# A twelve-sublayer decoder: last layer and VectorE's order redone, first rounding of the 8-bit weights on ScalarE

**Trace summary.** The page is one execution under the profiler, slowest core; times in us unless marked ns, Lnnn a source line. Parts: engine busy times, 40 slices in busy tenths (PEclk is TensorE's granted clock), DMA queues, the critical chain, the costliest instruction groups (busy, mean ns, idle before and its releaser), DMA issues.

```text
span 248.9 us, 4616 instructions; the slowest of 8 cores (241.1 to 248.9 us)
## 1 busy us (share of the span) xinstructions
PE 224.7 (90%) x1966; PEld 178.8 (72%) x1966; DVE 168.9 (68%) x348; ACT 68.3 (27%) x152; POOL 21.6 (9%) x37
## 2 busy tenths in 40 slices
PE   7899999999999997997859979989999997998695
PEld 6675566789778687975435957779999866963284
DVE  2528989889898889988995967352817388047711
ACT  2315256053213222723502012442112030601020
POOL 4103000000000000000003300000235000000000
PEclk9959999999999999999997999999999998589799
DMA  6999999799460000049100000700000000000000
GB/s 92 289 320 348 309 341 313 210 339 343 129 263 3 3 0 1 3 118 309 60 0 0 3 3 0 253 3 0 3 1 3 0 0 3 0 3 0 0 0 21
DMA packets 7769, 25.43 MB, mean 102 GB/s; under 512 B 1827, under 2 KB 5187, under 8 KB 6341
## 3 DMA queue, kind: packets, MB, share of 16 engines
q1 hardware_dynamic: 7750, 25.15, 32.1%
HBM read 25.02 MB, written 0.13 MB: 101 GB/s over the span
## 4 chain that ended last, share of the span: by engine, by line
PE 60%; DVE 28%; DMA 3%; ACT 3%; issue 2%; SPq 1%; POOL 1%; DVEq 0%; ACTq 0%
PE bank L278 58%; DMA w<-in_w0x 3%; DVE ng L1280 3%; DVE E L1637 2%; DVE o L1287 1%; SPq L1700 1%; DVE ng L1240 1%; POOL rstd L1645 1%; DVE mxraw L1328 1%; DVE mxraw L1338 1%; DVE h L1178 1%; PE bank L300 1%; DVE mxraw L1332 1%; DVE o L1511 1%; DVE mxw L1330 1%
## 5 line engine op out<-in xcount | busy, mean ns | idle before, releaser
L278 PE MATMUL bank<-identb 128*128 128x512 bf16 x111 | 30.1, 404 | 0.1
L1645 POOL TENSOR_TENSOR rstd<-ve,mhalf 128x1 f32<-128x1 f32 x12 | 6.6, 550 | 192.8 <-DVE ve L1173 192.8
L278 PE MATMUL bank<-hT,w 128*128 128x128 f32 x172 | 21.0, 279 | 2.0 <-ACT hT L939 1.4
L278 PEld LDWEIGHTS bank<-hT,w 128*128 128x128 f32 x172 | 19.8, 192 | 3.4 <-issue 1.9
L278 PEld LDWEIGHTS bank<-identb 128*128 128x128 bf16 x111 | 11.0, 104 | 12.4 <-issue 3.1
L939 ACT COPY hT<-bank 128x128 f32<-128x128 f32 x22 | 5.3, 269 | 51.4 <-PE bank L300 51.3
L278 PE MATMUL bank<-ident,mxraw 128*128 128x128 f32 x88 | 17.2, 278 | 1.3 <-DVE ng L1280 1.0
L278 PE MATMUL bank<-stepw,mxw 128*128 128x128 f32 x88 | 17.0, 275 | 0.0
L278 PE MATMUL bank<-nm,pick 128*128 128x128 f32 (+1 forms) x96 | 15.5, 310 | 0.4 <-DVE nm L1216 0.2
L278 PEld LDWEIGHTS bank<-ident,mxraw 128*128 128x128 f32 x88 | 13.7, 192 | 2.4 <-DVE ng L1280 1.3
L278 PEld LDWEIGHTS bank<-nm,pick 128*128 128x128 f32 x96 | 13.3, 213 | 2.0 <-DVE nm L1216 0.7
(11 more groups left out here) (273 smaller groups left out, 443.0 us busy)
## 6 DMA issues: line engine op xcount, KB each, us to landing
w2f<-in_w2f SPq DMA_DIRECT2D x1, 4104.0 KB, 18.6
mxraw<-in_mx SPq DMA_DIRECT2D x3, 1024.0 KB, 19.7
w0f<-in_w0f SPq DMA_DIRECT2D x3, 1024.0 KB, 14.6
w<-in_t SPq DMA_DIRECT2D x3, 768.0 KB, 6.6
w<-in_w SPq DMA_DIRECT2D x1, 2048.0 KB, 27.8
w0f<-in_w2f SPq DMA_DIRECT2D x1, 2048.0 KB, 8.9
mxraw<-in_ssm SPq DMA_DIRECT2D x1, 2048.0 KB, 12.3
w<-in_w SPq DMA_DIRECT2D x4, 256.0 KB, 5.5
```

Of the source, the lines that this page charges most:

```text
L278: return e.matmul(out, lhsT, rhs, start=start, stop=stop, skip_group_check=True)
L1645: e.tensor_tensor(rstd[:, :], ve[:, :], mhalf[:, :], ALU.pow).then_inc(*inc("rstd", L))
```

**Old kernel.**

- time, median of 3 runs: 249.69 us (249.08 to 250.0)
- the profiled execution: 250.73 us; span of its slowest core (7) 248.9 us
- spans of cores 0 to 7: 245.4, 246.9, 243.0, 245.9, 247.1, 241.1, 246.3, 248.9 us
- mean granted TensorE clock, cores 0 to 7: 0.972, 0.959, 0.979, 0.965, 0.959, 0.986, 0.958, 0.952
- busy, core 7: PE 90%, DVE 68%, ACT 27%, POOL 9%

**Reference program.**

```python
def qdq(x):                                    # layer 1 cross attention: 8-bit weights wq and wp, and its inputs
    s = jnp.maximum(jnp.max(jnp.abs(x), axis=-1, keepdims=True) / 127.0, 1e-08)
    return jnp.clip(jnp.round(x / s), -127.0, 127.0) * s
...
# layer 1 feed-forward: block-scaled weights and activations (blocks of 32)
q = jnp.round(x / scale) * scale
return jnp.clip(q, -max_norm, max_norm)
...
# layer 3 cross attention: k = v = context, q = the normed x
kv = jnp.einsum('bhil,bhjl->bijhl', k_, v_)
y = jnp.fft.irfft(jnp.fft.rfft(kv, n=2 * L) * kernel_f, n=2 * L)[..., :L]
out = y + kv * D[None, None, None, :, None]
out = jnp.einsum('bijhl,bhil->bjhl', out, q_)  # a sum over i, 8 terms
...
# layer 3 feed-forward: ternary weights w1, w3, w2
q = jnp.clip(jnp.round(w / s), -1.0, 1.0) * s
```

**Change tried.**

- Layer 1 attention: the key copy goes from VectorE to ScalarE. Of the two rounding operations on each half of the 8-bit weights, the first (scale, add a large constant) is done by ScalarE. The maximum of the second weight and some block maxima go into VectorE's waits for GpSimd and ScalarE; `normalise` comes before the second rounding operation. TensorE transposes the first 8-bit weight one step later.
- Layer 1 cross attention: half of the masks and zeroes of the score banks are set between the two passes, with 3 fillers.
- Block rounding (`mx_limit`): an operation that waited for the one before it changes places with the next.
- Layer 1 feed-forward: 8 and 15 fillers in place of 6 and 6 ahead of the gated activations' transposes.
- Layer 3 attention: VectorE rounds the third ternary weight after the maxima instead of before; two fillers ahead of the convolution matmuls.
- Layer 3 cross attention: VectorE only multiplies, in another order of the elements, and TensorE sums the 8 terms in PSUM with 16 matmuls in place of 4 operations (two reductions, two transposes); 6 fillers in place of 16.

```diff
         pick0 = sb("pick0", 16)
-        mhalf = sb("mhalf", 1)
+        mhalf, magic = sb("mhalf", 1), sb("magic", 1)
         spare = sb("spare", 5)
...
         PIECE = {"L1": 3, "L1x": 6}
-        FILL_DOWN = {"L1": 3, "L1x": 1, "L2": 7, "L3": 7, "L3x": 16}
+        FILL_DOWN = {"L1": 3, "L1x": 1, "L2": 7, "L3": 7, "L3x": 6}
...
                 for k in range(2):
+                    if k and L == "L1x":
+                        seed("L1x", (7,))
+                        warm(psum[7], 3)
+                        seed("L1x", range(4, 7))
                     for c in range(4):
...
                 elif L == "L3":
+                    warm(bk, 2)
                     conv(3, (0, 1))
...
                 softmax_values("L1")
-                q8_weight(0)
                 down("L1", "l1o", [("oT", "L1", c) for c in range(2)], oT, l1o)
...
                 mx_weight(5, range(2, 4))
-                seed("L1x")
+                seed("L1x", range(4))
                 scores("L1x", kTx)
...
                     bk = take(5 + half, "gqT", half)
-                    warm(bk, 6)
+                    warm(bk, (8, 15)[half])
                     if half == 0:
...
                 warm(psum[0], FILL_DOWN["L3x"])
-                w.wait_ge(*at("pd"))
                 for c in range(2):
-                    i = mm(bk[:, c * 128:c * 128 + 128], o[:, c * 128:c * 128 + 128], ident[:, :], stop=True)
+                    w.wait_ge(*at("pd", c, 1))
+                    for k in range(8):
+                        at_ = 1024 * c + 128 * k
+                        i = mm(bk[:, c * 128:c * 128 + 128], E[:, at_:at_ + 128], ident[:, :], stop=k == 7)
                 i.then_inc(*inc("down", "L3x"))
...
             mx_weight(4)
+            q8_weight(0)
             mx_weight(5, range(2))
...
+            def q8_weight_steps(n):
+
+                wt = (l1xq, l1xp)[n]
+                w.wait_ge(*at("rscale", "w", n))
+                for c in range(2):
+                    e.activation(wt[:, c, :], wt[:, c, :], ACT.Identity, bias=magic[:, :],
+                                 scale=q8s[:, 4 * n + 2 + c:4 * n + 3 + c]).then_inc(*inc("wsteps", n, c))
+
             def mx_weight(i):
...
             q_copy("L1", 1)
+            w.wait_ge(*at("kz", "L1"))
+            e.copy(kT[:, 0:512], psum[2][:, :]).then_inc(*inc("kT", "L1", sem="kTa"))
             v_copy("L1", 3)
...
             exps("L1")
+            q8_weight_steps(0)
+            mx_weight(4)
             q8_weight(0)
-            mx_weight(4)
             hT_copy("L1x")
...
             mx_weight(5)
+            q8_weight_steps(1)
             max_hi("L1x")
...
         def vector_program(e, w):
-            def norm(L, src, *ready):
+            def norm(L, src, *ready, meanwhile=None):
                 w.wait_ge(*at(*ready))
...
                 e.tensor_scalar(ve[:, :], mv[:, 1:2], EPS, None, ALU.add).then_inc(*inc("var", L))
-                if L == "L0x":
-                    split_k(0)
+                if meanwhile:
+                    meanwhile()
                 w.wait_ge(*at("rstd", L))
...
-            def norm_sum(L, b=3):
-
-                norm(L, psum[b][:, 0:256], "down", BEFORE[L])
+            def norm_sum(L, b=3, meanwhile=None):
+
+                norm(L, psum[b][:, 0:256], "down", BEFORE[L], meanwhile=meanwhile)
...
             def scale8(src, col, key, n=1):
+                amax8(src, col, key, n)
+                scales8(col, key, n)
+
+            def amax8(src, col, key, n=1):
                 e.tensor_reduce(q8s[:, col:col + n], src, AX, ALU.max, apply_absolute_value=True).then_inc(*inc("amax", *key))
+
+            def scales8(col, key, n=1):
                 w.wait_ge(*at("amax", *key))
...
-            def q8_weight_scale(n):
+            def q8_weight_amax(n):
                 w.wait_ge(*at("load", "w1x"))
-                scale8((l1xq, l1xp)[n], 4 * n, ("w", n), 2)
+                amax8((l1xq, l1xp)[n], 4 * n, ("w", n), 2)
...
                 for c in range(2):
-                    round8(wt[:, c, :], wt[:, c, :], q8s[:, 4 * n + c:4 * n + c + 1],
-                           q8s[:, 4 * n + 2 + c:4 * n + 3 + c], ("w", n, c)).then_inc(*inc("wdq", n))
+                    w.wait_ge(*at("wsteps", n, c))
+                    e.tensor_scalar(wt[:, c, :], wt[:, c, :], MAGIC, q8s[:, 4 * n + c:4 * n + c + 1], ALU.subtract, ALU.mult
+                                    ).then_inc(*inc("wdq", n))
...
                 e.tensor_scalar(c.bitcast(I32), src.bitcast(I32), EXPONENT, None, ALU.bitwise_and).then_inc(*inc("mxu", *key, 0))
-                w.wait_ge(*at("mxu", *key, 0))
                 e.scalar_tensor_tensor(out=u3, in0=a3, scalar=top, in1=s3, op0=ALU.mult, op1=ALU.min
                                        ).then_inc(*inc("mxu", *key, 1))
+                w.wait_ge(*at("mxu", *key, 0))
                 e.tensor_tensor(c3, c3, a3, ALU.max).then_inc(*inc("mxu", *key, 2))
...
             def l3x():
-                w.wait_ge(*at("hT", "L3x", 1))
                 w.wait_ge(*at("y", 3))
                 for c in range(2):
-                    pd = E[:, c * 1024:c * 1024 + 1024].rearrange("p (h j i) -> p h j i", h=H, j=8)
-                    l3x_products(e, c)
-                    w.wait_ge(*at("pq", c, 1))
-                    e.tensor_reduce(o[:, c * 128:c * 128 + 128].rearrange("p (h j) -> p h j", h=H), pd, AX, ALU.add
-                                    ).then_inc(*inc("pd"))
+                    y5 = y[:, :].rearrange("p (h c i j) -> p c h i j", c=2, i=8, j=8)
+                    pd = E[:, c * 1024:c * 1024 + 1024].rearrange("p (i h j) -> p h i j", i=8, h=H)
+                    qv = hT[:, c, :].rearrange("p (h i) -> p h i", h=H)
+                    w.wait_ge(*at("hT", "L3x", c))
+                    for half in range(2):
+                        t = slice(8 * half, 8 * half + 8)
+                        e.tensor_tensor(pd[:, t, :, :], y5[:, c, t, :, :], qv[:, t, :].unsqueeze(3).broadcast_to([128, 8, 8, 8]),
+                                        ALU.mult).then_inc(*inc("pd", c, half))
...
             e.tensor_tensor(x[:, :], x[:, :], psum[7][:, 0:256], ALU.add).then_inc(*inc("x", "L0"))
-            norm("L0x", x[:, :], "x", "L0")
+            norm("L0x", x[:, :], "x", "L0", meanwhile=lambda: split_k(0))
             l0x()
...
             l0x_out()
-            norm("L0F", x[:, :], "x", "L0x")
+            norm("L0F", x[:, :], "x", "L0x", meanwhile=lambda: mx_block_maxima(1, (0,)))
             for i in range(2, 4):
...
             gate(0, ("silu0", 0), ("gate0", 0, 1), 5, 512, ("gated0", 0))
-            mx_block_maxima(1, range(4))
+            mx_block_maxima(1, range(1, 4))
             mx_least(mxb[1][:, :], ("mxb", 1))
...
             mx_weight(4)
-            norm_sum("L1")
+            norm_sum("L1", meanwhile=lambda: mx_block_maxima(2, (0,)))
             for i in range(5, 7):
                 mx_weight(i)
-            k_copy("L1", 2)
-            mx_block_maxima(2, range(3))
             maxima("L1")
+            mx_block_maxima(2, (1,))
             max_lo("L1")
-            q8_weight_scale(0)
+            q8_weight_amax(0)
+            scales8(0, ("w", 0), 2)
+            mx_block_maxima(2, (2, 3))
+            normalise("L1")
             q8_weight(0)
-            mx_block_maxima(2, (3,))
             mx_least(mxb[0][:, :], ("mxb", 2))
-            q8_weight_scale(1)
-            normalise("L1")
-            norm_sum("L1x")
+            norm_sum("L1x", meanwhile=lambda: q8_weight_amax(1))
             w.wait_ge(*at("norm", "L1x"))
             q8(h[:, :], "q")
+            scales8(4, ("w", 1), 2)
             for i in range(7, 9):
...
             ternary(1)
-            ternary(2)
             maxima("L3")
             max_lo("L3")
+            ternary(2)
             normalise("L3")
...
-        def l3x_products(e, c):
-            y5 = y[:, :].rearrange("p (h c i j) -> p c h j i", c=2, i=8, j=8)
-            pd = E[:, c * 1024:c * 1024 + 1024].rearrange("p (h j i) -> p h j i", h=H, j=8)
-            qv = hT[:, c, :].rearrange("p (h i) -> p h i", h=H)
-            for half in range(2):
-                s = slice(8 * half, 8 * half + 8)
-                e.tensor_tensor(pd[:, s, :, :], y5[:, c, s, :, :], qv[:, s, :].unsqueeze(2).broadcast_to([128, 8, 8, 8]),
-                                ALU.mult).then_inc(*inc("pq", c, half))
```

More of the change, by code:

```diff
@@ L1647, in gpsimd_program @@
             e.memset(ones[:, :], 1.0).then_inc(*inc("ones", "all"))
+            e.memset(magic[:, :], MAGIC).then_inc(*inc("mhalf"))
             e.memset(mhalf[:, :], -0.5).then_inc(*inc("mhalf"))
```

**After the run.** Change in run time: -4.6%.

The changed kernel takes 239.03 us (median of 10 runs) against 250.36 us for the kernel before (10 runs): ratio 0.9536, 95% interval 0.9496 to 0.9577, 11.3 us faster between the medians. In some executions two or more cores of one die ran at a lower clock and the time was several per cent longer (250.8 and 252.0 us for the changed kernel, two cores at a mean clock of 0.91): the medians here count such runs, the ratios and their intervals do not. The time lies in the predicted range of 237.5 to 245.5 us, and 2.5 us under the predicted 241.5 us. The profiled execution took 237.33 us; its cores' spans are 233.1 to 235.5 us, where they were 241.1 to 248.9 us, and the mean granted TensorE clock is 0.993 to 1.000 on every core, where it was 0.952 to 0.986.

The account below looks back on a forecast made before the run. VectorE was taken to set the pace in the attention of layers 1 and 3, with TensorE at half clock near the end. 1.0 + 1.4 + 0.3 + 1.0 + 2.2 + 2.0 + 0.8 = 8.7, less 0.5: 8.2 us, to 241.5 us, range 237.5 to 245.5.

Parts of the forecast that it names:

- Keys copied by ScalarE, 1.0 us: Layer 1 attention: the key copy, moved from VectorE to idle ScalarE, can end about 1.0 us earlier.
- The second weight's maximum out of the way of the normalisation, 1.4 us: Layer 1 attention: first reciprocal no longer waits behind the second weight's maximum, as VectorE is free by then; 1.4 us.
- 0.5 us given back to TensorE: Deduction of about 0.5 us from the 8.7 us sum, for transposes put on TensorE's path.
- 0.3 us in the cross attention of layer 1: Layer 1 cross attention: VectorE loses two roundings of 0.35 us but gains a scale computation; 0.3 us gained.
- Maxima of layer 3 1.0 us earlier: Layer 3 attention: maxima no longer wait behind a 2.87 us ternary weight; scores were there some 1.0 us earlier.
- 2.2 us for the clock of layer 3: Layer 3 max subtraction and value products: 3.3 us gained if the clock holds, two thirds counted, 2.2 us.
- 2.0 us for the sums of the last cross attention: Last cross layer: two reductions of 1.22 us go, one replaced by about 0.5 us of matmuls; 2.0 us.
- 0.8 us of clock: Last cross layer: the low clock behind TensorE's pause should rise, an estimated 0.8 us.
- The added matmuls behind the last product: Last cross layer: matmuls replacing one of the two reductions, about 0.5 us behind the last product.
- a shorter pause: Last cross layer: a shorter pause there was to raise the low clock behind it, an estimated 0.8 us.
- Their case of half clock: Strongest slower case: fifteen fillers before second gated transpose run at half clock, delaying it some 4 us; 251 us; slower 0.03.

**Why the prediction was right, and where its sum was not.**

**The main cause.** The kernel became 11.3 us faster (250.36 to 239.03 us, ratio 0.9536, interval 0.9496 to 0.9577), and the largest part is TensorE's clock in the attention of layer 3. VectorE used to round a ternary weight (2.87 us) ahead of the row maxima, so TensorE stood still for 1.37 us; behind that pause the granted clock fell to 0.50, the lower of its two levels, on most cores, and the stretch from the query features to the next stage took 23.5 us on six of eight cores, against 18.9 us on the one core that kept its clock. In the new order it takes 18.1 us on all eight: 0.8 us of work and 4.6 us of clock. Four runs show the cause. With that order alone put into the kernel before, the stretch was 18.1 us on every core; with it alone (and two fillers) undone in the changed kernel, it was 22.1 to 23.7 us again, and the time was 4.3 us above that of the changed kernel without the fillers (242.4 against 238.1 us); with the late maxima kept but eight dummy matmuls that left only 0.69 us of the pause, it was 19.7 us on every core; and without the two new fillers, and with a pause of 0.56 us, it stayed at 18.1 us. So it is the long pause and not the VectorE work, and the order of VectorE shortens it enough, not the two fillers.

The Trainium skill, "TensorE: Matmul & The Clock Gate", Part 1, says that matmuls run at half the rate while the gate is in its low state, and that the gate's windows run freely, not in step with the kernel. The trace comes near the first: the same 16 max-subtraction matmuls took 3.65 us at a granted clock of 0.50 and 2.00 us at 1.00, 1.8 times. The second would fit that one core of the kernel before kept its clock through the same 1.37 us pause; no run here isolates it.

**Work and clock apart.** For the slowest core of each profile (core 7 before, 248.9 us; core 5 after, 235.5 us) the four stretches that shrank give 1.4 + 2.8 + 5.4 + 2.7 = 12.3 us of the 13.4 us; the rest is the start of the program, which varies between cores by 3.6 us before and 2.5 us after. These 13.4 us are those of one pair of executions; the medians differ by 11.3. Taking as work what cores with the full clock show, the work is 1.4 (layer 1 attention) + 1.7 (layer 1 cross attention and feed-forward, 43.6 to 41.9 us) + 0.8 (layer 3 attention) + 1.5 (last cross attention, 10.3 to 8.8 us) = 5.4 us, and the clock 1.1 + 4.6 + 1.2 = 6.9 us.

Point by point:

- **Keys copied by ScalarE, 1.0 us: right.** Counted from the first copy of the stage's features, the key copy ended at 6.05 us (VectorE, before) and at 4.85 us (ScalarE, after); the maxima started 0.8 us earlier.
- **The second weight's maximum out of the way of the normalisation, 1.4 us: right.** From the start of the maxima to the first reciprocal it was 8.06 us before and 6.56 us after, 1.5 us less. VectorE now waits 0.70 us for TensorE there.
- **0.5 us given back to TensorE: right in kind, too small.** The stage gained 1.4 us, where the two gains above come to 2.3 and the prediction had 1.9. TensorE has four more transposes on its way (0.60 us) and works without a pause from the output projection to the next features; VectorE's rounded result was ready at 87.53 us, and TensorE transposed it at 88.44, behind work of its own that ends in three fillers.
- **0.3 us in the cross attention of layer 1: mis-sized.** That stretch with the feed-forward gained 1.7 us at full clock. The first reciprocal of the cross attention comes 1.3 us earlier, counted from the stage's features: the maxima start 0.4 us earlier, since the two block roundings ahead of them took 5.74 us instead of 6.12 with their shorter waits (the added scale computation, 0.4 us, fell into the time that TensorE lost ahead of the features), and the way from the maxima to the reciprocal is 0.9 us shorter, by the two roundings that ScalarE took over (0.35 us each) and the shorter waits in the block rounding.
- **Maxima of layer 3 1.0 us earlier: right**, 0.8 us by cores at full clock.
- **2.2 us for the clock of layer 3: the step that failed most.** The slow matmuls were costed at 3.3 us (3.4 by its own rows), from the max subtraction and value products alone, and then cut to two thirds for the chance that the clock stays low. It measured 4.6 us: the convolution and transpose matmuls ahead of them, 3.1 us from their start to the max subtraction instead of 2.0, and the residual matmuls behind them ran slow too, and in no kernel without that pause did any core lose its clock there. The time is set by the slowest of eight cores, so a fall on six of eight counts whole.
- **2.0 us for the sums of the last cross attention plus 0.8 us of clock: the total near (2.7 us), the parts wrong, so the agreement is luck.** The change of work there was 1.5 us (10.3 to 8.8 us at full clock) and the clock behind it 1.2 us (eight fillers at 3.58 us before, 1.89 us after). The added matmuls behind the last product were put at 0.5 us. TensorE's 16 matmuls, each of two passes, take 3.73 us; they start behind six fillers at 217.86 us, when VectorE is all but done (217.98 us), so they stand almost whole behind the last product. What made up for most of it is overlap: the sum starts 2.38 us behind the start of the first product, because its first half needs only the first half of the products; the prediction had the matmuls behind products of 4.1 us. The products themselves became cheaper (2.50 us), but that moved nothing: with the old order of the elements put back they took 4.03 us and the sum still started 2.38 us behind the first. The new order of the elements paid on TensorE instead: without it the sum took 7.73 us and the stretch 12.8 us, more than the 10.3 us of the kernel before at full clock. The prediction counted neither that overlap nor the order of the elements. The six fillers hold the sum back too: its first half of the products was ready an estimated 1.1 us earlier (half of 2.50 us behind their start at 215.48 us); no run tried fewer. The reason given for the clock, a shorter pause, is not what the runs show: with layer 3's attention alone changed, the pause of 2.13 us stayed and the clock held all the same.
- **Left out of the sum: the clock at the end of layer 1's feed-forward,** 1.1 us on the slowest core. The fifteen fillers there were weighed as a risk only. They closed a pause of 2.11 us to 0.17 us; with six instead, the stretch was 42.9 to 43.3 us on six cores and 41.9 on two. Their case of half clock never came: the clock was 1.00 from 108 to 132 us on all eight cores.

So the direction and the part of VectorE's order were right. That the work came to 5.4 us against 5.2 predicted is partly luck: layer 1's attention gave 0.5 us less than predicted, what follows it 1.4 us more, layer 3's attention 0.2 and the last cross attention 0.5 us less. The gain of 11.3 us is 3.1 us above the predicted 8.2 (the kernel before measured 0.7 us more in ten runs than in the first three), and the clock more than covers that: 3.0 us in the sum, 6.9 us on the slowest cores.

**What to carry to other kernels.**

Where cores that run the same program differ in one stretch by microseconds, compare that stretch on the core with the full clock and on the slow one: the difference is the clock, and a TensorE pause as short as 1.4 us ahead of it can be the whole reason. Remove the pause by moving work of the other engine behind what TensorE waits for; dummy matmuls do the same for the clock but cost what they overrun (19.7 against 18.1 us here). Before a sum goes from VectorE to TensorE, cost the matmuls by their own rows with both fp32 passes, look at where they can start, and lay the elements out so that TensorE's weight loads read without a stride.

**What the runs showed of the hardware.**

- After a TensorE pause of 1.37 us the granted clock fell to 0.50 or was low on seven of eight cores of the kernel before and on all eight of the changed kernel with the ternary weight ahead of the maxima again; one core went through the same pause at full clock. After pauses of 0.56 and 0.69 us at the same place it fell on none of eight. In the last cross attention a pause of 2.13 us was followed by slow fillers on all eight cores of the kernel before (3.06 to 3.58 us for eight) and by fast ones (1.89 us) with only layer 3's attention changed: the same pause need not have the same effect.
- An fp32 read with a stride of 8 elements is dear on both engines: 128x128 weight loads took 338 ns against 192, and products of 128x512 elements 1068 ns against 684 (in the products the other operand changed too, from contiguous to one element repeated). The Trainium skill, "SBUF — State Buffer", in its note on cachelines under "Door 1: The DMA port swizzle", says that SBUF wants at least two accesses to the same 16-byte line for its full rate; a stride of 32 bytes touches each line once. The trace agrees in direction, at 1.8 and 1.6 times the duration.
